# DLRM tower on one core: ten picked tables in pairs, and the last chunk's interaction in three parts

## The diff under test

- Table 26 is picked too: ten picked tables in five pairs, 17 gathered ones, 68 indirect DMAs.
- The picked indices are loaded once as 10 x 512 integers, cast to fp32r by VectorE, and spread over the partitions by a matmul with a `chooser` matrix into PSUM; ScalarE copies them to `wanted`. The nine broadcast DMAs are gone.
- One VectorE comparison makes the one-hot of a pair, 125 x 1024, into a ring of ten buffers; the eighth row is no longer ScalarE's. There are 40 such comparisons instead of 63 of 125 x 512.
- Table buffers are 4 instead of 3. `pairs` is cleared by VectorE at the start. `stage` and `w1_sb` take the place of the picking buffers, so that `w1` is loaded once the picks are done.
- `embT` holds the samples in plain order, and the groups of gathered tables are 4, 3, 3, 3, and the four last ones.
- The last chunk's interaction is cut in three: `low_gram` (the ten low columns, which go through `stage` and the DMA), `early_gram` (all pairs of the first 23 slots, the first three K tiles), both ahead of the last gathered group, and `late_gram` (the four columns of the last group, which are the fourth K tile) behind it. Layer 1 of that chunk multiplies the first three K tiles and then the fourth.
- The order of transposes, interactions and layers is written out; all of chunk 2's layers come ahead of the last chunk's `early_gram`.

```diff
-PICKED = (3, 4, 7, 8, 12, 13, 16, 19, 20)
+SETS = ((3, 4), (7, 8), (12, 13), (16, 19), (20, 26))
+PICKED = tuple(t for tables in SETS for t in tables)
-TABLEBUFS = 3
+TABLEBUFS = 4
+HOTBUFS = 10
+HOTS_FIRST = 2
...
+    LATE = F - QUADS
+    EARLY_GROUPS = -(-(LATE - K) // TGROUP)
+    GROUP_STARTS = [K + -(-(LATE - K) * q // EARLY_GROUPS) for q in range(EARLY_GROUPS + 1)] + [F]
...
+            def spread(p):
+                if p >= 1:
+                    pe.wait_ge(s_wanted, p)
+                for t in range(PAIR):
+                    last = nc.tensor.matmul(wide[:, t, :], chooser[:, PAIR * p + t, :], ids_f[:, :],
+                                            start=True, stop=True)
+                last.then_inc(s_spread, 1)
...
+                for k in range(first, PICK_ROWS):
+                    pe.wait_ge(s_onehot, p * PICK_ROWS + k + 1)
+                    for t in range(PAIR):
+                        times(high, t, k, False, False)
+                        last = times(low, t, k, False, k == PICK_ROWS - 1)
+                    last.then_inc(s_used, 1)
...
+            transposes(18)
+            early_gram(0)
+            early_gram(1)
+            last_transposes()
+            late_gram(0)
+            late_gram(1)
+            pe.wait_ge(s_moved[LASTC % 2], moved_count(LASTC))
+            for o in h1_order(LASTC):
+                bank_free(LASTC, o)
+                layer1_tiles(LASTC, o, range(TILES - 1))
             for e in range(2):
-                pe.wait_ge(s_pairs[e], REGIONS * CHUNKS)
...
+                pe.wait_ge(s_late[e], REGIONS)
+            for o in h1_order(LASTC):
+                layer1_tiles(LASTC, o, range(TILES - 1, TILES))
+            layer2(LASTC)
+            layer3(LASTC)
...
+            def one_hot(p, k):
+                n = p * PICK_ROWS + k
+                if n >= HOTBUFS:
+                    dve.wait_ge(s_used, n - HOTBUFS + 1)
+                nc.vector.tensor_scalar(onehot[:, n % HOTBUFS, :, :], wanted[:, p % 2, :, :], rownum[:, k:k + 1],
+                                        None, ALU.is_equal).then_inc(s_onehot, 1)
...
+            def wanted_out(p):
+                act.wait_ge(s_spread, p + 1)
+                if p >= 2:
+                    act.wait_ge(s_onehot, (p - 1) * PICK_ROWS)
+                nc.scalar.copy(wanted[:, p % 2, :, :], wide[0:PR, :, :]).then_inc(s_wanted, 1)
```

More of the change, by code:

```diff
@@ L72, in dlrm_tower @@
     PR = picked[0].shape[0] // PICK_ROWS
+    PAIR = 2
+    PAIRS = K // PAIR
+    HOTS = PAIRS * PICK_ROWS
     BLOCKS = P // QUADS
@@ L120, in dlrm_tower @@
         y_sb = sb("y_sb", [1, B])
[L122 to L135, removed]
+        acc = ps("acc", [P, 4, BANK])
+        wide = ps("wide", [P, 2, BANK])
+        tp = ps("tp", [P, 2, TGROUP, P])
         s_ids = sem("s_ids")
+        s_idsp = sem("s_idsp")
         s_w1 = sem("s_w1")
@@ L169, in dlrm_tower, with h1_order, h2_bank, y_bank @@
         s_yout = sem("s_yout")
+        def h1_order(c):
+            return (0, 1, 2, 3) if c % 2 == 0 else (2, 3, 0, 1)
         def h1_bank(o):
[L173 to L212, removed]
+            return acc[:, o, 0:P]
+        def h2_bank(c, o):
+            return h1_bank(h1_order(c)[o])
+        def y_bank(c):
+            return h2_bank(c, 0)[0:1]
         def h1_done(c, o):
@@ L220, in h1_left @@
             return 2 * c + h1_order(c).index(o) // 2 + 1
[L222 to L240, removed]
@@ L244, in dlrm_tower, with moved_count, products, sample @@
-        EARLY = (2, 3)
-        LATE = ((CHUNKS * NG - 2, CHUNKS * NG - 1), ())
-        assert NG == 5 and REGIONS == 2
+        def moved_count(c):
+            return 16 * MOVES * (c // 2 + 1)
+        def products(h, columns):
+            return wide[:, h, 0:REGION * columns].rearrange("p (g n) -> p g n", g=REGION)
+        def sample(c, s, g):
+            return c * P + s * BLOCKS + g
+        def of_sample(c, s, g, a, b):
+            return embT[:, sample(c, s, g):sample(c, s, g) + 1, a:b].rearrange("d o t -> d (o t)")
@@ new lines, in emb_out, with end_out, columns_out @@
+        def emb_out(copy, n):
+            c, (a, b) = n // NG, GROUPS[n % NG]
+            return copy(embT[:, c * P:(c + 1) * P, a:b], tp[:, n % 2, 0:b - a, :].rearrange("d t b -> d b t"))
+        def end_out(copy, bank):
+            a = LATE + HALF * bank
+            return copy(embT[:, LASTC * P:(LASTC + 1) * P, a:a + HALF],
+                        tp[:, bank, 0:HALF, :].rearrange("d t b -> d b t"))
+        def columns_out(copy, c, h, s, rows_of, tiles):
+            b0 = sample(c, s, h * REGION)
+            for j in range(QUADS):
+                last = copy(pairs[QUAD * j:QUAD * j + rows_of.shape[0], tiles, b0:b0 + REGION],
+                            rows_of[:, :, j:j + QUADS * (tiles.stop - tiles.start - 1) + 1:QUADS]
+                            .rearrange("p g r -> p r g"))
+            return last
@@ new lines, in pairs_out, with stage_out @@
+        def pairs_out(copy, c, h, strips):
+            for s in strips:
+                rows_of = products(h, F - 1)[QUAD * s:QUAD * s + F]
+                columns_out(copy, c, h, s, rows_of[:, :, LOW:F - 1], slice(0, TILES))
+                b0 = s * BLOCKS + h * REGION
+                last = copy(stage[:, c % 2, :, b0:b0 + REGION],
+                            rows_of[0:LOW, :, 0:LOW].rearrange("p g r -> p r g"))
+            return last
+        def stage_out(copy, c, strips):
+            for s in strips:
+                last = copy(stage[:, c % 2, :, s * BLOCKS:(s + 1) * BLOCKS],
+                            wide[QUAD * s:QUAD * s + LOW, 0, 0:BLOCKS * LOW]
+                            .rearrange("p (g r) -> p r g", g=BLOCKS))
+            return last
@@ new lines, in early_out, with late_out @@
+        def early_out(copy, c, h, strips):
+            for s in strips:
+                rows_of = products(h, LATE - 1 - LOW)[QUAD * s:QUAD * s + LATE - 1]
+                last = columns_out(copy, c, h, s, rows_of, slice(0, TILES - 1))
+            return last
+        def late_out(copy, c, h, strips):
+            for s in strips:
+                rows_of = products(h, F - LATE)[QUAD * s:QUAD * s + F]
+                last = columns_out(copy, c, h, s, rows_of, slice(TILES - 1, TILES))
+            return last
@@ L265, in _ @@
             sp.dma_start(idx[:, :, :], ids).then_inc(s_ids, 16)
-            for i in range(TABLEBUFS):
-                load_picked(i)
+            sp.dma_start(ids_int[:, :], ids_picked).then_inc(s_idsp, 16)
+            for i in range(K):
+                load_table(i)
             sp.dma_start(w2_sb[:, :, :], w2).then_inc(s_small, 16)
@@ L271, in _ @@
             sp.dma_start(b2_sb[:, :], b2).then_inc(s_small, 16)
[L272 to L276, removed]
+            sp.wait_ge(s_cleared, 1)
             for j in range(QUADS):
@@ L291, in _ @@
                                  stage[0:u1, c % 2, u0:u1, :]).then_inc(s_moved[c % 2], 16)
-                if c > 0:
-                    store_y(c - 1)
-            store_y(CHUNKS - 1)
+            for c in range(CHUNKS):
+                store_y(c)
             sp.wait_ge(s_y, 16 * CHUNKS)
@@ L320, in _ @@
         def _(pe):
[L321 to L342, removed]
-                last.then_inc(s_pick, 1)
+            def spread(p):
[5 more added lines that the diff above has]
+                last.then_inc(s_spread, 1)
@@ L359, in gram_region @@
                         pe.wait_ge(s_pairs[e], n - 1)
-                for i in range(REGION):
-                    for s in range(QUADS):
-                        of = embT[:, c, h * REGION + i, s, :]
-                        last = nc.tensor.matmul(products(h)[QUAD * s:QUAD * s + F, i, :], of, of[:, 1:F],
-                                                start=True, stop=True)
-                last.then_inc(s_gram, 1)
-            def layer1_tiles(c, o, tiles, begins, ends):
-                for n, r in enumerate(tiles):
+                interact(of_sample, lambda s, g: products(h, F - 1)[QUAD * s:QUAD * s + F, g, :],
+                         REGION, F, 1, F, c, h * REGION).then_inc(s_gram, 1)
@@ new lines, in low_gram, with early_gram @@
+            def low_gram():
+                c, needed = LASTC, LASTC * NG
+                pe.wait_ge(s_emb[needed % 2], needed // 2 + 1)
+                for e in range(2):
+                    pe.wait_ge(s_pairs[e], REGIONS * c - 1)
+                interact(of_sample, lambda s, g: wide[QUAD * s:QUAD * s + LOW, 0, g * LOW:(g + 1) * LOW],
+                         BLOCKS, LOW, 1, LOW + 1, c, 0).then_inc(s_lowgram, 1)
+            def early_gram(h):
+                for bank in range(2):
+                    pe.wait_ge(s_emb[bank], (END + 1 - bank) // 2)
+                for e in range(2):
+                    if h == 0:
+                        pe.wait_ge(s_stage[e], 1)
+                    else:
+                        pe.wait_ge(s_pairs[e], REGIONS * LASTC)
```

(221 more changed lines are left out.)

305 lines of the change are left out of this document (103 added, 202 removed).

## The computation

```python
e = jnp.stack([tbl_0[ids[:, 0]], ..., tbl_26[ids[:, 26]]], axis=1)   # (512, 27, 128), f32
interactions = jnp.einsum('bnd,bmd->bnm', e, e)
i, j = jnp.triu_indices(27, k=1)
z = interactions[:, i, j]                                            # (512, 351)
h = jnp.concatenate([z, dense_ctx], axis=1)                          # (512, 367)
h = jnp.maximum(h @ W_top1 + b_top1, 0.0)                            # 512 wide
h = jnp.maximum(h @ W_top2 + b_top2, 0.0)                            # 256 wide
y = h @ W_top3                                                       # (512, 1)
```

## The kernel as it stood

| | before |
|---|---|
| median of 3 runs | 124.6 us (123.99 to 124.68) |
| the profiled execution, its own time | 125.28 us |
| its span | 123.4 us |
| PE / PEld busy | 95.1 / 78.1 us |
| DVE / ACT busy | 65.8 / 62.1 us |
| POOL busy | 77.1 us |
| share of the chain of waits: POOL, "issue", PE | 60%, 19%, 8% |
| mean granted TensorE clock | 0.931 |

### Profiler output for the unedited kernel

How to read it: one execution, slowest core, us unless ns; L and a number is a source line. 1 busy time by engine, 2 the same in 40 slices (tenths; PEclk the granted TensorE clock), 3 DMA queues, 4 the chain that set the end, 5 groups by cost and what they waited for, 6 DMA issues and landing times.

```text
span 123.4 us, 3514 instructions
## 1 busy us (share of the span) xinstructions
PE 95.1 (77%) x1472; PEld 78.1 (63%) x1472; DVE 65.8 (53%) x178; ACT 62.1 (50%) x145; POOL 77.1 (62%) x80
## 2 busy tenths in 40 slices
PE   4922999594879989296988097999679948678793
PEld 4922768382758657073876076999579928677691
DVE  0065448755798884769059707942496140583212
ACT  0009172919799691949138807832484302572121
POOL 3877888878888888877878787877777750000000
PEclk9996579999999999999999965799999995899999
DMA  1899884858576799842112122221212210000000
GB/s 46 175 266 214 204 243 138 227 161 216 147 230 183 189 233 255 213 153 90 56 48 68 44 72 56 61 59 52 61 51 65 54 64 0 5 8 4 6 0 0
DMA packets 6147, 13.63 MB, mean 110 GB/s; under 512 B 2198, under 2 KB 2458, under 8 KB 6004
## 3 DMA queue, kind: packets, MB, share of 16 engines
q1 hardware_dynamic: 3828, 8.69, 26.1%
q0 software_dynamic: 2304, 4.72, 15.1%
HBM read 13.28 MB, written 0.00 MB: 108 GB/s over the span
## 4 chain that ended last, share of the span: by engine, by line
POOL 60%; issue 19%; PE 8%; DMA 5%; DVE 2%; SPq 2%; POOLq 1%
POOL rows L314 60%; PE hid L370 3%; PE gram L363 2%; DMA rows<-in_tbl_dram,idx 2%; SPq L290 2%; DMA pairs<-stage 2%; DMA idx<-in_ids_dram 1%; DVE pairs L193 1%; PE hid L388 1%; PE acc L370 1%; POOLq L95 1%; DVE stage L195 1%; PE tp L396 1%; PE tp L352 0%; DVE h L482 0%
## 5 line engine op out<-in xcount | busy, mean ns | idle before, releaser
L314 POOL DMA_INDIRECT rows<-in_tbl_dram,idx x72 | 76.2, 1058 | 22.7 <-issue 21.6
L334 PE MATMUL acc<-onehot,high 125*128 125x512 f32 x72 | 29.2, 434 | 12.9 <-issue 5.1
L497 DVE TENSOR_SCALAR onehot<-wanted,rownum 125x512 fp32r<-125x512 int32 x63 | 26.0, 482 | 8.2 <-DMA wanted<-in_ids_picked_dram 8.2
L334 PEld LDWEIGHTS acc<-onehot,high 125*128 125x128 f32 x72 | 13.8, 201 | 20.4 <-ACT onehot L577 6.8
L341 PE MATMUL acc<-onehot,low 125*128 125x512 f32 x72 | 26.3, 412 | 0.0
L193 DVE COPY pairs<-gram 27x64 f32<-27x64 f32 x64 | 13.8, 216 | 14.4 <-PE gram L363 13.5
L363 PE MATMUL gram<-embT 128*27 128x26 f32 x1024 | 15.0, 202 | 7.4 <-issue 3.8
L363 PEld LDWEIGHTS gram<-embT 128*27 128x27 f32 x1024 | 12.7, 115 | 10.1 <-issue 8.7
L193 ACT COPY pairs<-gram 27x64 f32<-27x64 f32 x64 | 13.1, 205 | 11.3 <-PE gram L363 10.3
L501 DVE TENSOR_TENSOR low<-table,high 125x1024 fp32r<-125x1024 f32 x9 | 11.1, 1229 | 13.3 <-ACT high L564 13.3
L564 ACT CAST high<-table 125x1024 fp32r<-125x1024 f32 x9 | 9.4, 1048 | 14.7 <-issue 11.5
(11 more groups left out here) (35 smaller groups left out, 61.1 us busy)
## 6 DMA issues: line engine op xcount, KB each, us to landing
table<-in_tbl_dram SPq DMA_DIRECT2D x9, 448.0 KB
wanted<-in_ids_picked_dram SPq DMA_DIRECT2D x9, 250.0 KB
rows<-in_tbl_dram,idx POOLq DMA_INDIRECT x72, 4.8
w_sb<-in_w_dram SPq DMA_DIRECT2D x1, 1024.0 KB, 14.1
w_sb<-in_w_dram SPq DMA_DIRECT2D x1, 512.0 KB, 8.7
table<-in_tbl_dram SPq DMA_DIRECT2D x9, 52.0 KB
pairs<-in_dense_dram SPq DMA_DIRECT2D x4, 8.0 KB
pairs<-stage SPq DMA_DIRECT2D x4, 4.5 KB
```

The costliest lines, as they stand in the source:

```text
L314: pool.indirect_dma_start(rows[:, c % ROWBUFS, t, :], None, gathered[t], bass.IndirectOffsetOnAxis(ap=idx[:, c, t:t + 1].bitcast(U32), axi ...
L334: nc.tensor.matmul(acc[i % 2][:, :], high[:, i % 2, k, :], onehot[:, i % 2, k, :], start=(n == 0), stop=False)
L497: nc.vector.tensor_scalar(onehot[:, i % 2, k, :], wanted[:, i % TABLEBUFS, :], rownum[:, k:k + 1], None, ALU.is_equal).then_inc(s_onehot, 1)
```

## Measured

Run time went up by 10.6%.

| | before | after |
|---|---|---|
| median | 124.64 us (123.99 to 125.92, 4 runs) | 138.63 us (137.23 to 140.75, 4 runs) |
| ratio of the two | | 1.106, 95% interval 1.094 to 1.118 |
| the profiled execution, its own time / its span | 125.28 / 123.4 us | 137.53 / 135.7 us |
| mean granted TensorE clock | 0.931 | 0.849 |

What follows compares the result with a forecast made beforehand. GpSimd was taken to bound the kernel up to its last gather. From a 123.4 us span, 5.0 (gathers) and 8 (tail) came off and 2 (TensorE lateness) went on: span near 112, run 113.5 us, range 110.5 to 118.

Steps and rivals of the forecast that it cites:

- GpSimd bounds the kernel; four gathers fewer bring the last one to near 97 us.: Gathers on GpSimd: bound up to the last gather; four fewer take away 5.0 to 5.5 us, so it lands near 97.
- The wide comparisons cost 0.7 us each, 28 us in all, and picks end some 5 us sooner.: VectorE one-hots: 40 comparisons of 1024 elements, 28 us against 26.0; picks without index DMAs end some 5 us sooner.
- TensorE must hold about 6 us more, I allow 2 us of lateness.: TensorE before the last gather: chunk 2's layers and early interaction add about 6 us, nearly paid by earlier picks; 2 us late.
- The breaks were priced at nothing.: Small matmuls in the tail: the prediction named no breaks, only 256 small matmuls at 2.8 us, today's rate.
- The tail is 13 us.: After the last landing: 12.4 us of work, with gaps 13; copies, DMA and chunk 2's rest leave, 8 us in all.
- The sum.: Whole kernel: 123.4 - 5.0 - 8 + 2, a span near 112 us, and 113.5 us as a run.
- The strongest way to the other side: Wide one-hots at half rate stall gathers, picks end near 72, kernel at 126 us; slower as a whole given 0.03.

## Review

### Why the prediction was wrong

I forecast 113.5 us, with 110.5 to 118 as the range and 0.95 for faster; the kernel took 138.63 us, slower by 10.6%. The main cause is the new order of TensorE's work behind the picks, in which chunk 2's interaction comes after the layers of both chunks before it, and chunk 2's layers come right behind its own copies and stage DMA. With the new picks kept and the last interaction left in one piece, the time fell from 136.6 to 122.2 us when this order was put back to the old one. (The runs with the old order were on another chip; against the kernel before on the same chip the two are 1.099 and 0.973.) The order put back alone, with the cut kept, gave 130.5 us. There TensorE was idle for 19.0 us behind the picks instead of 23.1, and its 1782 matmul records took 53.5 us instead of 57.2, at a granted clock of 0.83 instead of 0.77.

The cut into three is the second cause. In the old order it costs 130.5 - 122.2 = 8.2 us. In the new one the difference is only 138.6 - 136.6 = 2 us, which the spread of the runs does not tell from nothing, as the low sweep fills a wait that the new order makes. (A sweep is the run of small matmuls of one part of an interaction over the 128 samples of a chunk, 256 matmul records.)

- **"GpSimd bounds the kernel; four gathers fewer bring the last one to near 97 us."** Right about the gathers: the last one started at 93.3 us instead of 99.67, so its rows landed near 96. GpSimd then no longer bounds anything: its share of the chain of waits went from 60% to 0.
- **"The wide comparisons cost 0.7 us each, 28 us in all, and picks end some 5 us sooner."** Right for the comparisons: 746 ns each, 27.2 us in all. The first interaction starts 7.1 us earlier (55.46 against 62.57), which is better than forecast.
- **"TensorE must hold about 6 us more, I allow 2 us of lateness."** This is the step that failed. The last transposes started at 117.3 us, some 21 us after the rows had landed, and not 2. Three things were wrong in it.
  - The allowance did not follow from its own terms. The picks' 5 us cannot pay for the 6 us of added work, because the last rows land 5 us sooner as well: 57.6 (62.6 less 5) + 39.6 (the stage before) + 6 is 103 us, 6 us behind a landing at 97.
  - The added work was mis-sized. From the first interaction to the last transposes TensorE was busy for 43.9 us instead of 31.2, so 12.7 us more and not 6. The rows of the kernel before would have given half of it: the work of chunk 2 that stood behind the last landing (24 records of layer 1, layers 2 and 3) was 6.5 us there. The low and the early sweep took the other 6.0 us, as the cut makes 1536 small matmul records out of 1024.
  - The idle time was taken as unchanged. In this stage it went from 8.4 to 18.0 us. In the old order chunk 2's interaction runs ahead of chunk 1's layers, so that its copies and stage DMA pass under other work; the change broke this. With the cut taken out and the new order kept, TensorE waited 5.7 us at one place for chunk 2's stage DMA. In the changed kernel itself the low sweep fills that place, and what grew there is the breaks inside the sweeps of small matmuls: behind the picks 12.7 us in eight breaks, against 3.8 us in four before. (A break is a gap inside a sweep for which the profile shows no engine that is waited for.)
- **The breaks were priced at nothing.** I had read such a row, 227 records of 256 with a gap of 1.74 us behind them in the last interaction before the change, and counted only its busy time. With 64 matmul records put in far ahead, two of the last chunk's three breaks came 64 records earlier, and the third 64 later. The fetch of a piece of code starts 0.5 to 0.7 us before each of the three, so they belong to the instruction stream. They are not what the order changes: with the order put back and the cut kept they were still 12.1 us.
- **"The tail is 13 us."** It was 18.4 us from the last transposes to the end (135.7 - 117.3). The cut does take copies and DMA out of it: with one piece in the same order the tail is 22.6 us. Of the excess, the late sweep has 2.4 us (5.2 with its break of 1.7, for 2.8), layer 1 has 2.1 (6.2 for 4.1) and the transposes with their copy 1.4 (2.5 for 1.1). The granted clock was 0.50 from 117 to 130 us; the same 32 records of layer 1 took 3.8 us where it was 1.00. The Trainium skill, "TensorE: Matmul & The Clock Gate", Part 1, says that the throttled clock is the default and that activity releases it. The trace agrees, with 0.50 in and after stretches with gaps and 1.00 from 76 to 95 us, which are mostly layers.
- **The sum.** 123.4 - 5.0 - 8 + 2 is 112.4 us of span; with the 1.9 us between span and time before the change (125.28 - 123.4) that is 114.3 us and not 113.5. This slip is small beside the miss.
- **The strongest way to the other side** was put at half the rate of the comparisons and stalled gathers. Neither came. I had looked for the danger in the picks, and it lay in the order behind them, which the diff writes out line by line.

What stays open: the order was put back as a whole, so the share of its parts (chunk 2's interaction ahead of chunk 1's layers, transposes between blocks of layer 1, chunk 2's layers 2 and 3 around the last interaction) was not measured. Nor was the clock's share apart from the gaps that go with it. With everything behind the picks as before, the stretch there still took 65.7 us in the profile against 60.8, and its breaks in sweeps were 8.1 us against 3.8. Why the sweeps break longer behind the new picks, with 12 pieces of code fetched against 11, no run tells.

### What to carry to other kernels

When a bound is lifted from one engine, write down the next engine's program in its new order and ask at each block what it waits for; a block moved next to its own producer turns a hidden copy and DMA into an idle stretch, here 5.7 us at one place, and a new piece of work looks free in that idle stretch while it costs 8 us in a good order. The new picks and four gathers fewer, with the old order, were worth 2.7%, so halves of a change deserve their own timing. An earlier start pays for added work only if the finish that it is held against stays where it was. Price a sweep of many tiny matmuls with its breaks and with the clock behind them, and not by its busy time alone.

### What the runs showed of the hardware that I had not expected

- TensorE's instruction stream has places, 128 matmul records (with their 128 weight loads) apart, at which sweeps of small matmuls often stop. A sweep is 256 records and 2.8 to 4.9 us of busy time, and eight such stops took 0.4 to 2.1 us each in the changed kernel. The fetch of a 16384-byte piece of code starts 0.5 to 0.7 us before three of them. Fetches during a layer of 128 x 128 x 128 matmuls showed no such stop.
- Half the small records, by bf16 operands, took the pieces of code from 16 to 10, the breaks in sweeps from 12.7 to 3.2 us, and the stretch behind the picks from 80.3 to 64.1 us, 11.4 us of that in busy time. The waits for other engines' copies rose from 8.7 to 14.0 us.
- The 125 x 1024 comparison from f32 took 746 ns where the 125 x 512 one from int32 took 482 ns on average, so that 40 of the one cost 27.2 us and 63 of the other 26.0 us.
